# Denominators turned by VectorE's 32x32 transpose, one key tile of two chunks in a step

### Which function is being tuned?

```python
# per batch entry: N = 2048 nodes, 256 features, H = 4 heads of Dh = 64, CHUNK = 256, Nc = 8
h = relu(layernorm(x))
q, k, v = (h @ W.T + b for W, b in ((Wq, bq), (Wk, bk), (Wv, bv)))      # split into heads
scores = clip(einsum('bhnd,bhjcd->bhnjc', q, kc) / sqrt(Dh), -10, 10)   # j: chunk, c: key in it
scores = where(mask == 0, -10, scores)                                  # mask: adjacency
attn = softmax(scores, axis=-1)                                         # over the keys of one chunk
ctx = einsum('bhnjc,bhjcd->bhnd', attn, vc)                             # summed over the chunks
x = x + layernorm(ctx @ Wo.T + bo + h) * gamma + beta
# second layer: graph attention on relu(layernorm(x)), softmax over all neighbours, elu, residual
```

### Which lines change?

A step takes one key tile of each of two neighbouring chunks instead of both tiles of one chunk, and two steps complete the pair. The four 32-row groups of a bank hold (chunk, head), and `ps_n` has two banks, one for each half of a head's 64 features; the half held for the second chunk is the other one, so the rows of `woT` are loaded in a new order and the second bank's sums are swapped between the halves of the partitions by a DMA for each pass. The denominators come from a matmul with ones, repeated over 32 rows, into one bank. VectorE transposes this bank in 32x32 blocks to SBUF, inverts one column of every block, and transposes the inverse, broadcast, back into the same bank, from which the numerators are scaled. The gather and scatter DMAs, the selection matrices, the two-part inverse and the broadcast matmuls go. The exponentials have four buffers instead of three, the masks another schedule, the first x block one load instead of two. In the tail the last pair's inverse is made in two halves of the queries, the output projection takes the last parts into the bank one by one, and one residual sum and its statistics move from the loop to the tail.

```diff
-EXS = LEAD + 1
+EXS = 4
-LAG = 7
-NS = LAG + 2
-RE = P // (2 * HC)
+PAIRS = NC // 2
+NG0 = NIT0 * PAIRS
+NS = 6
+RE = P // 4
-MASKS = ((2, 0, 1, 1, 1, 1, 1, 1), (1, 0, 1, 0, 1, 1, 0, 1),
-         (1, 1, 0, 1, 1, 0, 1, 1), (1, 0, 0, 0, 0, 0, 1, 0), (0, 1, 0, 1, 0, 1, 0, 1), (0, 1, 0, 0, 1, 1, 0, 0))
+MASKS = ((2, 0, 1, 1, 1, 1, 1, 1), (0, 1, 0, 1, 0, 1, 0, 1), (1, 1, 0, 1, 0, 1, 0, 1),
+         (0, 1, 0, 0, 0, 1, 0, 0), (0, 1, 0, 1, 0, 1, 0, 1), (0, 1, 0, 0, 1, 1, 0, 0), (0, 1, 0, 1, 0, 0, 0, 0))
...
-    ps_n, ps_r = (s.ps(n, [P, IB]) for n in ("ps_n", "ps_r"))
+    ps_n = s.ps("ps_n", [P, 2, IB])
...
+    def key_tile(c, k):
+        return c // 2 * 2 * TPC + k * TPC + c % 2
...
+            def swap(it):
+                sp.wait_ge(added, it * ADDS + ADDS - 1)
+                if it >= 2:
+                    sp.wait_ge(y_proj, it // 2 * 2)
                 for k in range(2):
-                    sp.dma_start(rec[k * 2 * NC:k * 2 * NC + 2 * HC, hf % 2, :].bitcast(F32).rearrange("r (i e) -> r i e", i=RE),
-                                 rec_t[:, k, :].bitcast(F32)).then_inc(rec_moved, 16)
+                    sp.dma_start(ctx[half(k), it % 2, :], chunks[half(1 - k), 1, :]).then_inc(swapped, 16)
...
             def weigh(it, c):
 
-                for t in range(TPC):
-                    pe.wait_ge(probs, (it * NC + c) * 2 + t + 1)
-                    for e in range(0, P, QUARTER):
-                        mm = pe.matmul(ps_n[e:e + QUARTER, :], vt[:, it % 2, c * TPC + t, e:e + QUARTER],
-                                       ex[:, (it * NC + c) % EXS, t, e // DH, :], start=(t == 0), stop=(t == TPC - 1),
-                                       tile_position=(0, e))
-                mm.then_inc(num_done, 1)
+                g = it * NC + c
+                for k in range(2):
+                    pe.wait_ge(probs, 2 * g + k + 1)
+                for b in range(2):
+                    if c % 2 == 0 and g:
+                        pe.wait_ge(num_saved, g - 1 + b)
+                    for k in range(2):
+                        for h in range(2):
+                            q, e = (k * 2 + h) * 32, h * DH + (b ^ k) * 32
+                            mm = pe.matmul(ps_n[q:q + 32, b, :], vt[:, it % 2, key_tile(c, k), e:e + 32],
+                                           ex[:, g % EXS, k, h, :], start=(c % 2 == 0), stop=(c % 2 == 1),
+                                           tile_position=(0, q))
+                    if c % 2 or b:
+                        mm.then_inc(num_done, 1)
...
+            def total(G):
+                for k in range(2):
                     for h in range(2):
-                        q, g = tile_of(it * NC + cc, h), it * NC + cc
-                        parts = [pair_sum[:, g % PSS, h, :]] if g < PAIRED else [ex[:, g % EXS, t, h, :] for t in range(TPC)]
-                        for k, part in enumerate(parts):
-                            mm = pe.matmul(ps_d[q * 32:(q + 1) * 32, :], onehot[:, c % HC // 2, :], part, start=(c % HC == 1),
-                                           stop=(c % HC == HC - 1 and k == len(parts) - 1), tile_position=(0, 32 * q))
+                        q = (k * 2 + h) * 32
+                        mm = pe.matmul(ps_d[q:q + 32, :], held.ones[:, 0:32], pair_sum[:, (2 * G + k) % PSS, h, :],
+                                       start=True, stop=True, tile_position=(0, q))
                 mm.then_inc(den_done, 1)
 
-            def broadcast(g, dst):
-                pe.matmul(dst, sel[:, g % 2 * 2 + g % HC // 2, :], rec[:, g // HC % 2, :], start=True, stop=True).then_inc(spread, 1)
...
-                    old = g0 + c - LAG
-                    if old >= 0:
-                        pe.wait_ge(rec_moved, (old // HC + 1) * 32)
-                        pe.wait_ge(scaled, old)
-                        broadcast(old, ps_r[:, :])
...
                     if c % 2:
-                        pe.wait_ge(summed, min(g0 + c + 1, PAIRED))
-                        if c % HC == 1 and g0 + c > 1:
-                            pe.wait_ge(den_saved, (g0 + c) // HC)
-                        total(it, c)
+                        G = (g0 + c) // 2
+                        pe.wait_ge(summed, 2 * G + 2)
+                        if G:
+                            pe.wait_ge(scaled, 2 * G)
+                        total(G)
...
+            def face(G):
+                dve.wait_ge(den_done, G + 1)
+                dve.transpose(den[:, :], ps_d[:, :]).then_inc(faced, 1)
+
+            def invert(G):
+                dve.wait_ge(faced, G + 1)
+                dve.reciprocal(den_t[:, :], den[:, :].rearrange("p (e i) -> p e i", i=RE)[:, :, 0]).then_inc(inverted, 1)
+                dve.wait_ge(inverted, G + 1)
+                dve.transpose(ps_d[:, :], den_t[:, :].unsqueeze(2).broadcast_to([P, IB // RE, RE])).then_inc(spread, 1)
+
+            def scale(G, b):
+                dve.wait_ge(spread, G + 1)
+                dve.wait_ge(num_saved, 2 * G + b + 1)
+                dve.tensor_tensor(num_slot(G, b), ps_d[:, :], num_slot(G, b), ALU.mult).then_inc(scaled, 1)
...
                             clip(g, t)
-                        if t == 0:
-                            hf = (g0 + c) // HC - 1
-                            if hf >= 0 and c % HC == 1:
-                                invert(hf)
-                                high_rec(hf)
-                                low_rec(hf)
-                            if g0 + c >= LAG:
-                                scale(*divmod(g0 + c - LAG, NC), ps_r[:, :])
+                        step = g0 + c
+                        if t == 0 and step and c % 2 == 0:
+                            face(step // 2 - 1)
+                        if t == 1 and step and c % 2 == 0:
+                            G = step // 2 - 1
+                            invert(G)
+                            scale(G, 0)
+                        if t == 0 and step >= 3 and c % 2:
+                            scale(step // 2 - 1, 1)
...
-            for c in range(1, HC):
-                scale(last, c, ps_s[:, (c - 1) // 2, (c - 1) % 2, :])
-            dve.wait_ge(den_done, NIT0 * NC // 2)
-            dve.reciprocal(den[:, :], ps_d[:, :]).then_inc(inverted, 1)
-            for c in range(HC, NC):
-                scale(last, c, late_bank(c)[:, :])
-            add_late()
+            invert_last(0)
+            scale_last(0)
+            invert_last(1)
+            scale_last(1)
+            add_x(n - 1, 0)
+            statistics(1, n - 1, 0, finish=False)
             add_x(n - 1, 1)
             statistics(1, n - 1, 1)
+            add_residual_h(n, 0, ps_s[:, 0, :, 0:F])
             statistics(0, n, 0)
```

More of the change, by code:

```diff
@@ L132, in stage_layer0 @@
     den_t = s.sb("den_t", [P, IB // RE])
[L133 to L137, removed]
+    chunks = s.sb("chunks", [P, 2, IB])
+    ctx = s.sb("ctx", [P, 2, IB])
+    xin, hb, y = (s.sb(n, [P, TI, F]) for n in ("xin", "hb", "y"))
     hnorm = s.sb("hnorm", [P, 2, NT])
@@ L193, in stage_layer0 @@
     exponent_set, lim_set = sems("mh", "lim")
[L194 to L197, removed]
+    x_in = sems("x0", "x1", "x2", "x3")
+    wk_in, wv_in, wq_in, wo_in, wo_swapped_in = sems("wk", "wv", "wq", "wo", "wos")
+    ident_in, small_in, w1_in, bo_in, wq_scaled, bias_made = sems("ident", "small", "w1", "bo", "wqs", "bias")
     adj_in = sems("adj0", "adj1")
@@ L224, in nodes, with slot_tiles, weighed, num_slot @@
         return ap[n * IB:(n + 1) * IB, :].rearrange("(t p) f -> p t f", p=P)
[L226 to L231, removed]
+    def key_tile(c, k):
+        return c // 2 * 2 * TPC + k * TPC + c % 2
+    def slot_tiles(ap, c):
+        return ap[:, key_tile(c, 0):key_tile(c, 1) + 1:TPC, :]
+    def weighed(g):
+        return g // 2 * 3 + (3 if g % 2 else 1)
+    def num_slot(G, b):
+        return num[:, (2 * G + b) % NS, :]
+    def add_count(G, b):
+        return G // PAIRS * ADDS + (max(G % PAIRS, 1) - 1) * 2 + b + 1
     masks, g = {}, FIRST_MASKS
@@ L238, in stage_layer0, with masks_of, masks_through @@
             g += count
-    def masks_through(it, c):
-        return FIRST_MASKS + sum(len(m) for key, m in masks.items() if key <= (it, c))
+    def masks_of(step):
+        return masks.get(divmod(step, NC), ())
+    def masks_through(step):
+        return FIRST_MASKS + sum(len(masks_of(k)) for k in range(step + 1))
     def first_masks(b):
@@ L366, in _ @@
                         sp.dma_start(bo_row[:, :], d["bo"].partition_broadcast(P)).then_inc(bo_in, 16)
-                    hf = (it * NC + c) // HC - 1
-                    if hf >= 0 and c % HC == 0:
-                        gather(hf)
-                    if hf >= 0 and c % HC == 1:
-                        scatter(hf)
+                    step = it * NC + c
+                    if it and c == 3:
+                        swap(it - 1)
                     if it == NIT0 - 2 and c == 3:
@@ L380, in _ @@
                         sp.wait_ge(m01_made, NI * NC)
```

(225 more changed lines are left out.)

169 lines of the change are left out of this document (53 added, 116 removed).

### What did one profiled run look like?

How to read it: one execution, slowest core, us unless ns; L and a number is a source line. 1 busy time by engine, 2 the same in 40 slices (tenths; PEclk the granted TensorE clock), 3 DMA queues, 4 the chain that set the end, 5 groups by cost and what they waited for, 6 DMA issues and landing times. The chain is left out here.

```text
span 600.9 us, 10332 instructions; the slowest of 8 cores (597.4 to 600.9 us)
## 1 busy us (share of the span) xinstructions
PE 571.2 (95%) x3854; PEld 213.4 (36%) x3854; DVE 488.4 (81%) x590; ACT 325.1 (54%) x593; POOL 291.0 (48%) x192
## 2 busy tenths in 40 slices
PE   4999999999999999999999999987999999999995
PEld 3563223223234233333333343464233333333331
DVE  5547788988997898768986577683999999999974
ACT  2555787767784769665876656326951261201202
POOL 1203646876778888578887579840000400400301
PEclk9999999989999999999999999999999999999998
DMA  8631444224230015111021000613900030030001
GB/s 219 135 107 34 119 119 95 70 74 110 74 103 8 4 42 138 39 39 37 5 72 41 2 22 5 138 39 68 163 1 1 1 66 6 2 71 1 20 19 35
DMA packets 42922, 35.19 MB, mean 59 GB/s; under 512 B 25320, under 2 KB 33384, under 8 KB 42872
## 3 DMA queue, kind: packets, MB, share of 16 engines
q1 hardware_dynamic: 42872, 34.53, 23.5%
HBM read 29.56 MB, written 4.23 MB: 56 GB/s over the span
## 5 line engine op out<-in xcount | busy, mean ns | idle before, releaser
L713 DVE SCALAR_TENSOR_TENSOR ex<-ps_s,mask_log 128x1024 f32<-128x1024 f32 x128 | 155.0, 1217 | 46.4 <-PE ps_s L460 46.4
L1111 POOL TENSOR_TENSOR pair_sum<-ex 128x1024 f32<-128x1024 f32 x63 | 149.8, 2377 | 86.2 <-ACT ex L939 53.1
L939 ACT ACTIVATE ex<-ex 128x1024 f32<-128x1024 f32 x128 | 135.3, 1057 | 74.3 <-DVE ex L713 74.0
L460 PE MATMUL ps_s<-qT,kT 64*128 64x512 f32 x512 | 141.1, 620 | 3.9 <-DVE ex L713 3.6
L469 PE MATMUL ps_n<-ex,vt 128*32 128x512 f32 x1024 | 124.7, 605 | 0.0
L1335 PE MATMUL ps_n<-pr,hT 128*32 128x512 f32 x1024 | 122.8, 597 | 1.2 <-DVE pr L1412 1.2
L1412 DVE SCALAR_TENSOR_TENSOR pr<-rho,tau,m 128x2048 f32<-128x2048 f32 x48 | 112.3, 2394 | 0.0
L1574 POOL TENSOR_TENSOR fill<-whall,einv 128x512 f32<-128x512 f32 x8 | 20.4, 2564 | 157.8 <-DVE einv L1431 157.8
L460 PEld LDWEIGHTS ps_s<-qT,kT 64*128 64x128 f32 x512 | 51.6, 186 | 68.0 <-issue 38.3
L1124 POOL TENSOR_TENSOR ctx<-ctx,num 128x512 f32<-128x512 f32 x46 | 60.9, 1325 | 13.9 <-DVE num L735 13.3
L1346 PE MATMUL ps_d<-pr,vrep 128*32 128x512 f32 x480 | 61.8, 592 | 0.0
(11 more groups left out here) (174 smaller groups left out, 570.5 us busy)
## 6 DMA issues: line engine op xcount, KB each, us to landing
adjt<-in_adjT SPq DMA_DIRECT2D x32, 512.0 KB, 4.0
kT<-s_er SPq DMA_DIRECT2D x1, 2048.0 KB, 14.8
xo<-s_x SPq DMA_DIRECT2D x4, 512.0 KB, 10.0
out<-eb SPq DMA_DIRECT2D x8, 256.0 KB, 2.6
ex<-in_x SPq DMA_DIRECT2D x3, 512.0 KB, 9.5
xin<-in_x SPq DMA_DIRECT2D x3, 512.0 KB, 7.2
s_x<-y SPq DMA_DIRECT2D x3, 512.0 KB, 4.4
rho<-s_er SPq DMA_DIRECT2D x3, 512.0 KB, 10.3
```

Of the source, the lines that this page charges most:

```text
L460: mm = pe.matmul(ps_s[:, t, h, :], kT[half(h), it % 2, jt * P:(jt + 1) * P], qT[half(h), it % 2, :], start=True, stop=True)
L713: dve.scalar_tensor_tensor(out=ex[:, g % EXS, t, :, :], in0=ps_s[:, t, :, :], scalar=-LIM, in1=mask_log[:, it // KC % 2, c * TPC + t, :].u ...
L939: nc.scalar.activation(e, e, ACT.Exp).then_inc(probs, 1)
L1111: nc.gpsimd.tensor_tensor(pair_sum[:, g % PSS], ex[:, g % EXS, 0], ex[:, g % EXS, 1], ALU.add).then_inc(summed, 1)
```

### What were the times without the change?

| | before |
|---|---|
| time, median of 3 (range) | 602.12 us (601.92 to 604.38) |
| profiled execution, its own time | 602.69 us |
| span of its slowest core | 600.9 us |
| spans of all cores | 597.4 to 600.9 us |
| granted TensorE clock, by core | 0.989 to 0.997 |
| busy on that core: TensorE, VectorE | 571.2 us (95%), 488.4 us (81%) |
| busy: ScalarE, GpSimd | 325.1 us (54%), 291.0 us (48%) |

### What was predicted before the run?

The prediction took TensorE to set the pace in the attention loop, with VectorE near full after the change. 602 - 7 (loop) - 5 (tail) = 590 us, the start about even; 576 to 604 us in 8 of 10 cases.

### Did it help?

The edit cost 1.3% of the run time.

| | before | after |
|---|---|---|
| time, undisturbed executions | 602.12 us (601.92 to 604.38) | 609.75, 610.81, 611.31 us |
| ratio, 95% interval | | 1.0132 (1.0098 to 1.0166) |
| profiled execution, span of its slowest core | 602.69, 600.9 us | 611.31, 609.5 us |
| start of the last denominator matmul of the loop | 381.08 us | 391.37 us |
| start of the second layer on TensorE | 415.40 us | 423.49 us |

In two further executions after the change (631.57 and 632.68 us) two cores of one die had a lower granted clock (0.938 to 0.942) than the others; they are left out of the ratio. The change made the kernel 1.3% slower. The loop ends 10.3 us later (391.37 - 381.08), the tail is 2.2 us shorter (415.40 - 381.08 = 34.3 us, 423.49 - 391.37 = 32.1 us), and the second layer takes as long as before within half a microsecond.

A forecast was written before the change was run, and what follows sets the result against it.

The forecast's parts named there:

- TensorE loses the broadcasts, about 24 us: Attention loop: 57 broadcasts of inverted denominators leave TensorE, each counted at 0.41 us to the next score's start.
- A transpose costs about what the scaling costs, 0.68 us: VectorE in the loop: two 128x512 transposes for each of 32 chunk pairs, 64 x 0.68 = 44 us.
- A transpose of twice that: Loop: at 1.36 us each VectorE gains 74 us against 46 us of slack; about 617 us; slower 0.17.
- VectorE has 46 us of slack in the loop and takes the 30 us: Loop: 44 us of transposes less 13 us of casts and subtractions fit VectorE's waiting for scores, leaving at most 15 us gain.
- The loop gains 7 us: Attention loop: 7 us of TensorE's 24 us counted, as both engines are then near full and masks slow first passes.
- The tail gains 5 us: Between last sums and first statistics: 14.4 us about halved by an inverse in two halves, less a deferred residual sum.

### Why was the prediction wrong?

The kernel was forecast to go from 602 to 590 us, at most 604, and went to 610: slower by 1.3% and outside the range. The main cause is a queue order that the sum did not look at. In every second step VectorE turns, inverts and turns back the denominators, about 1.7 us of new work, and the first half of a residual sum stands behind it. That sum empties the bank that TensorE needs for the second half of the output projection. TensorE, which sets the pace, waited 2.7 us there three times (0.5 to 0.8 us before), and on the slowest core the granted clock fell to half for 3.41 us each time. With that one 0.68 us sum moved ahead of the inverse, and nothing else changed, the kernel took 598.3 us, a ratio of 0.9932 to the kernel before: the whole loss of 8 us and 4 us more hung on it. Besides, a broadcast cost half of what was counted, and TensorE waits 12 us for GpSimd's pair sums.

- *TensorE loses the broadcasts, about 24 us.* The direction held, the size was off. The 0.41 us between the start of a broadcast and the start of the next score was taken as the cost of each of 57. But the scores are half-height matmuls (64 of 128 rows) that share the array (eight take 1.99 us, each with a record of 0.62), and the scores behind the broadcast ran longer in turn. From the first score to the weighing a step went from 2.14 to 1.92 us; that is 0.22 us each, 13 us in all.
- *A transpose costs about what the scaling costs, 0.68 us.* Right: 0.71 us out of the bank and 0.73 us back, 44 us for 62 of them. A transpose of twice that was named as the strongest way to a longer time, 617 us; it did not come about, and the time rose by another way.
- *VectorE has 46 us of slack in the loop and takes the 30 us.* This is the step that failed: 30 us is the net new work, and the loop was taken to gain as long as it fits into the slack. The slack was added up over the loop, while what counts is what stands ahead of a result that TensorE waits for. VectorE kept 40.7 us of waiting for scores after the change, so it never became full (its masks also took 9 us less than before, 42.2 in place of 51.6 us, which the sum did not have), and TensorE's idle time still rose from 6.6 to 25.1 us: 8.1 us for the residual (2.1 before), 12.4 us for GpSimd's pair sums (none before), 3.5 us for the scaling (none before). A pair sum now needs both chunks of a pair, so it is made one step before its use and not two, and a mask in VectorE's queue that holds it can reach TensorE: GpSimd's pair sums waited 62.0 us for masks (33.1 before). With the transposes and reciprocals left out the kernel took 588.2 us and these idle times were 3.1, 7.0 and 0 us.
- *The clock was not in the sum.* Four stretches of 3.41 us at half clock in the loop of the slowest core, one before, are 5 us more; three of them begin at the three long stalls and went with them when the residual was moved.
- *The loop gains 7 us.* It lost 10.3: 18.5 us of idle time and 5.1 us of clock, less 13 us of broadcasts.
- *The tail gains 5 us.* It gained 2.2. Between the last sums and the first statistics it took 10.1 us where it was 14.4 and about 7 was forecast: one more sum with its statistics and a residual sum that TensorE had made before now stand there, and a 128x2 operation that takes 0.17 us elsewhere took 2.13 us beside a GpSimd addition of 2.35 us. From these statistics to the second layer it took 423.49 - 402.17 = 21.3 us, where it was 415.40 - 396.08 = 19.3.

What stays open: the 12.4 us that TensorE waits for pair sums. That dropping GpSimd's wait for the masks does not win them is shown: with the residual sum moved, the kernel took 637.2 us without this wait and 598.3 us with it. Masks placed earlier in VectorE's step, which may bring the pair sums forward, were not tried.

### What carries over to other kernels?

Slack summed over a loop does not say that an engine can take more work: for each result that the pacing engine waits for, list what stands ahead of it in the giving engine's queue, in the step in which it is needed, and put short results that free a bank ahead of long chains. Price a matmul that shares the array by the distance between two fixed points around it, with and without, and not by its record or by the next start. A wait that no data needs may keep two engines apart; price the contention before it is taken out.

### What did the runs show of the hardware?

A VectorE operation on 128x1024 masks (int32 to int8, SBUF to SBUF) took 0.68 us at the least. Where GpSimd waited for the masks before its two-input additions, the two mask operations took 0.82 and 0.68 us on the mean; where it did not wait and the additions ran at the same time, 2.05 and 1.61 us, and the kernel took 39 us longer (637.2 against 598.3 us). By the Trainium skill, "SBUF — State Buffer", section "Who interferes with whom", VectorE and GpSimd share one pair of SBUF ports under an exclusive lock: a VectorE operation in a mode that uses this pair too, which its `tensor_scalar` can enter, and a GpSimd operation wait for each other's whole instruction. The trace agrees: the mask operation that started at 103.00 us, 0.48 us after an addition of 2.36 us, ended at 105.42, after the addition (104.88). A 128x2 `tensor_scalar` of 0.17 us in the tail of the changed kernel took 2.13 us: it started 0.25 us after an addition of 2.35 us and ended 0.03 us after it.

On the slowest core of the changed kernel the granted clock of TensorE, at 2.4 GHz before, was at 1.2 GHz for 3.41 us from within 0.6 us of the end of each stall of 2.69 us, with the matmuls behind at 3.4 to 3.7 us in place of 1.99. Such a drop is not a fixed price of such a stall: on core 6 of the same execution the first of the three stalls was followed by one, the second and third were not, and the matmuls behind these took 2.00 and 1.99 us. Nor did it come with the longest stalls alone: of two stalls of 1.96 us on the slowest core the one that ended at 72.95 us was followed by such a stretch and the one at 95.42 us was not; the stalls of 1.73 us at 227 and of 1.43 us at 296 us were not.
